# Count matrix of the edges: lane marks built by GpSimd and VectorE together, slot rows zeroed in another stage

## The chip, the cores and the metric

One Trainium2 chip, one core in use. The number is the device time of one execution in microseconds; the median of 3 runs of the kernel before is 2757.5 us (2757.32 to 2758.56).

## The reference, cut to what matters

The program is a four-layer graph network on 1250 nodes with 512 features and 20000 edges, each layer a graph part and a feed-forward part. What matters here is the matrix that counts the edges between each pair of nodes. The convolution of the first layer and the mean layers use it.

```python
deg = jax.ops.segment_sum(jnp.ones_like(dst2, dtype=h.dtype), dst2, num_segments=n)
out = jax.ops.segment_sum(msgs, dst2, num_segments=n)
neigh = jax.ops.segment_sum(feature[src], dst, num_segments=n)
agg = jax.ops.segment_sum(x[s], d, num_segments=n)
```

The first two lines are of the first layer, the third and the fourth of the third and the fourth layer's graph parts.

These sums over edges are products with one matrix A, where A[i, j] is the number of edges between node i and node j. The kernel computes A once, keeps a copy in DRAM and loads it again for the mean layers. The feed-forward parts are mixtures of 8 experts. Their rows are scattered to slots in DRAM (`x_slots`), which must hold zeros where no row goes, and `y_slots` past the part that the first mixture writes must hold zeros too.

## The kernel before, in words

The program is a sequence of stages. Each is a block in which every engine has its own queue, written out in order; a barrier stands between two stages, and after it GpSimd clears the semaphores of the stage before. The change touches two stages.

`sort_edges` (block at L197) puts the edges into an order by source tile of 125 nodes. It computes a position for each of the 20000 edges on VectorE, and GpSimd writes 157 groups of 128 records of 11 floats into `table` in DRAM by indirect DMA (L136). Beside this it normalizes the input (L467) and makes the first projection. SyncE's queue loads the inputs, feeds the rows of keys (L221), then, once GpSimd has filled the tile `blank` with zeros (L240), writes `blank` 14 times to `x_slots` (L225) and 5 times to `y_slots` (L230), 512 KB each, and then loads the weights of the next stages (L1081 to L1084).

`count_matrix` (block at L481) makes A. The sorted records are loaded as `recs`, 128 partitions by SC = 176 blocks by 11 floats: field 0 is the node's lane within its tile of 125, field 1 the other node. Each block is one matrix product over its 128 edges: stationary operand `w`, 128 x 125, with a one where the lane is (the lane marks), moving operand `hot`, 128 x 1250, with a one at the other node. VectorE makes both for each block by comparing a row of numbers (`iota16`) with the record's field, all in 16-bit floats, in three steps that follow each other: 500 columns of `hot` (L501), then `w` (L504), then the other 750 columns of `hot` (L505). `w` and `hot` have two buffers each. TensorE takes the blocks in pairs in a loop whose bounds are read at run time, one loop for each of the 10 tiles, three products per block of 500, 500 and 250 columns (L520), all with the same `w`. ScalarE copies a finished tile out of PSUM (L532) and SyncE's queue stores it (L487). GpSimd has nothing to do in this stage.

The order of the work around the count is set by VectorE's queue: L501 waits until the first product of the block two back has read its columns, L504 until that block's last product is done. The next stage is `convolutions` (its first products at L1113); it starts after the barrier, when the last tile's store has landed.

Of the kernel before, what the change touches and what calls it, by code (L numbers as in the profile page):

```python
# [5 lines left out]
F32 = mybir.dt.float32  # L6
BF16 = mybir.dt.bfloat16
F16 = mybir.dt.float16
# [37 lines left out]
def build(nc, a, out):  # L46
# [23 lines left out]
    with ctx:  # L70
# [69 lines left out]
        def sort_edges(rec, pos_i, loads, w1s, w_ld, hs, HID, pe_bounds):  # L140
# [34 lines left out]
            blank = sb("blank", [128, 2, D], F32, c)  # L175
# [14 lines left out]
            blank_made, blank_put = sem("blank_made"), sem("blank_put")  # L190
# [6 lines left out]
            with nc.Block() as block:  # L197
                @block.sync
                def _(sp):
# [22 lines left out]
                    sp.wait_ge(blank_made, 1)  # L222
                    v = x_slots.rearrange("(n u p) d -> n p u d", u=2, p=128)
                    for n in range(SLOT_TILES // 2):
                        sp.dma_start(v[n], blank[:]).then_inc(blank_put, 16)  # L225

                    v = y_slots.rearrange("(n u p) d -> n p u d", u=2, p=128)
                    reached = 2 * N // 256
                    for n in range(reached, SLOT_TILES // 2):
                        sp.dma_start(v[n], blank[:]).then_inc(blank_put, 16)  # L230
                    loads(sp)
                    sp.wait_ge(blank_put, 16 * (SLOT_TILES - reached))

                @block.gpsimd
                def _(pool):
                    nc.gpsimd.memset(fill[:], 0.0).then_inc(null_made, 1)
                    pool.wait_ge(null_made, 1)
                    nc.gpsimd.memset(fill[:, :, RW - 1:RW], -1.0)
                    nc.gpsimd.memset(fill[:, :, 0:1], -1.0).then_inc(null_made, 1)
                    nc.gpsimd.memset(blank[:], 0.0).then_inc(blank_made, 1)  # L240
                    pool.wait_ge(null_put, 16)
                    pool.wait_ge(ld_attr, 32)
                    scatter_records(pool, rec, pos_i, range(FULL + 1), put, ready)
                    pool.wait_ge(put, 16 * (FULL + 1))
# [224 lines left out]
        def count_matrix(Asb, edge_pairs):  # L469

            recs = sb("recs", [S, SC, RW], F32, c)
            w = sb("w", [S, 2, P], F16, c)
            hot = sb("hot", [S, 2, N], F16, c)
            iota16 = sb("iota16", [S, N], F16, c)
            zero = sb("zero", [S, 512], F16, c)
            C0 = COLS[0][1]
            ld, zeroed, w_made, hot_made, stored = (sem(n) for n in ("recs_loaded", "zeroed", "first_columns_made", "last_columns_made", "A_stored"))
            first_used = [sem(f"first_columns_used{h}") for h in range(2)]
            used = [sem(f"marks_used{h}") for h in range(2)]
            tile_done, tile_kept = sem("tile_done"), sem("tile_kept")  # L480
            with nc.Block() as block:  # L481
                @block.sync
                def _(sp):
                    sp.dma_start(recs[:], table.rearrange("(p c) w -> p c w", p=S)).then_inc(ld, 16)
                    for t in range(T):
                        sp.wait_ge(tile_kept, t + 1)
                        sp.dma_start(A_dram[:, t, :], Asb[:, t, :]).then_inc(stored, 16)  # L487
                    sp.wait_ge(stored, 16 * T)

                @block.vector  # L490
                def _(dve):
                    nc.vector.memset(zero[:], 0.0).then_inc(zeroed, 1)
                    nc.vector.tensor_copy(iota16[:], iota[:]).then_inc(zeroed, 1)
                    dve.wait_ge(zeroed, 2)
                    dve.wait_ge(ld, 16)
                    for n in range(SC):
                        h = n % 2
                        dst = recs[:, n, 1:2]
                        if n >= 2:
                            dve.wait_ge(first_used[h], n // 2)  # L500
                        nc.vector.tensor_scalar(hot[:, h, 0:C0], iota16[:, 0:C0], dst, None, ALU.is_equal)  # L501
                        if n >= 2:
                            dve.wait_ge(used[h], n // 2)
                        nc.vector.tensor_scalar(w[:, h], iota16[:, 0:P], recs[:, n, 0:1], None, ALU.is_equal).then_inc(w_made, 1)  # L504
                        nc.vector.tensor_scalar(hot[:, h, C0:N], iota16[:, C0:N], dst, None, ALU.is_equal).then_inc(hot_made, 1)  # L505

                @block.tensor
                def _(pe):
                    pe.wait_ge(zeroed, 1)
                    for t in range(T):  # L510
# [4 lines left out]
                        with pe.Fori(edge_pairs[t], edge_pairs[t + 1]) as n:  # L515
                            for h in range(2):
                                for j, (c0, cn) in enumerate(COLS):
                                    if j < 2:
                                        pe.wait_ge((w_made, hot_made)[j], n * 2 + (h + 1))
                                    last = nc.tensor.matmul(bank[0:P, 3 * (t % 2) + j, 0:cn], w[:, h], hot[:, h, c0:c0 + cn], start=False, stop=False, skip_group_check=True)  # L520
                                    if j == 0:
                                        last.then_inc(first_used[h], 1)
                                last.then_inc(used[h], 1)
# [1749 lines left out]
```

## Time and profile before

| | us |
|---|---|
| median of the runs | 2757.5 |
| profiled execution, its own time | 2758.61 |
| span of the profiled execution | 2756.8 |
| TensorE busy in it | 2013.4 (73%) |
| VectorE busy | 1429.3 (52%) |
| ScalarE busy | 689.5 (25%) |
| GpSimd busy | 613.3 (22%) |
| mean granted TensorE clock | 0.874 |

The span is the time from the first to the last instruction. The shares are means over many stages with different limits. PE is TensorE's products, PEld its loads of the stationary operand, DVE VectorE, ACT ScalarE, POOL GpSimd, SP SyncE; a "q" behind a name is that engine's instruction queue, so SPq is where SyncE's transfers are issued. L501 is line 501. Times in a row are microseconds, unless they are the mean or the min/median/max of a group, which are nanoseconds. "Idle before" in brackets is how long the engine stood still ahead of a row, and what ended that. Durations of successive VectorE instructions overlap, so what one costs is the distance from its start to the next start.

### The profile page before, as it was taken

The page shows a single profiled execution, that of the slowest core. Times are in us where ns is not written, and L with a number is a line of the kernel's source. Part 1 is how long each engine was busy: PE and PEld are TensorE (multiplying, and loading weights), DVE is VectorE, ACT ScalarE, POOL GpSimd, SP SyncE. Part 2 cuts the span into 40 slices and gives each one's busy share as a digit, 9 for nine tenths or more (in the row PEclk, how much of TensorE's full clock was granted, in tenths as well). Part 3 has the DMA queues.
Part 4 walks back from the last instruction along what each step waited for, and adds up shares of the span by engine and source line. Part 5 has one row for each costly group of instructions (what it writes and reads, how often), then busy time and mean ns, then how long its engine had stood idle before and what let it go on. Part 6 is the DMA issues. An engine that isn't in the chain of part 4 may idle for free. (4 is left out here: it accounts for less than half of the span.)

```text
span 2756.8 us, 28568 instructions
## 1 busy us (share of the span) xinstructions
PE 2013.4 (73%) x8181; PEld 1082.4 (39%) x8181; DVE 1429.3 (52%) x3087; ACT 689.5 (25%) x2542; POOL 613.3 (22%) x603
## 2 busy tenths in 40 slices
PE   5652798558397784988799999996471995599353
PEld 4642346446242221333344444332450452354342
DVE  8880792512578886877534755645216015502621
ACT  4421000122147883222102232330120100100120
POOL 1777000120326773776000000000101000000011
PEclk9996899579699996999899999988595997799576
DMA  6351110362536775777020000001452000000253
GB/s 96 76 186 29 44 54 10 106 227 99 166 87 196 218 215 134 212 208 192 19 61 8 1 1 1 1 1 34 164 197 94 2 0 21 35 0 0 100 187 108
DMA packets 142241, 247.42 MB, mean 90 GB/s; under 512 B 50633, under 2 KB 68907, under 8 KB 141496
## 3 DMA queue, kind: packets, MB, share of 16 engines
q0 software_dynamic: 51104, 113.76, 15.1%
q1 hardware_dynamic: 80796, 117.17, 13.3%
q10 hardware_dynamic: 10230, 15.14, 1.8%
q8 instruction: 53, 0.87, 0.1%
q14 instruction: 58, 0.48, 0.1%
HBM read 193.92 MB, written 52.01 MB: 89 GB/s over the span
## 5 line engine op out<-in xcount | busy, mean ns | idle before, releaser
L908 POOL DMA_INDIRECT x_slots<-xn,pos_i x40 | 47.5, 1187 | 1467.5 <-DVE pos_i L1032 926.8
L1921 DVE TENSOR_REDUCE mxp<-bank 125x1 f32<-125x500 f32 (+1 forms) x240 | 123.7, 584 | 160.4 <-PE bank L1803 160.4
L1584 PE MATMUL bank<-pv,w 128*125 128x512 f32 x352 | 189.1, 654 | 15.6 <-DVE pv L1614 15.6
L136 POOL DMA_INDIRECT edge_table<-rec,pos_i x157 | 166.3, 1059 | 105.9 <-DVE pos_i L440 55.6
L1409 PE MATMUL bank<-q,wT 125*128 x528 | 143.4, 388 | 54.7 <-DVE prod L1423 45.6
L1390 ACT ACTIVATE prod<-prod 128x64 f32<-128x64 f32 x704 | 171.0, 244 | 42.2 <-DVE prod L1423 41.2
L2010 PE MATMUL bank<-A,xn 125*128 125x500 f32 (+1 forms) x480 | 168.3, 512 | 1.8 <-PEq L547 1.8
L1565 POOL DMA_INDIRECT vg<-v_rows,idx x160 | 152.4, 952 | 66.4 <-issue 46.3
L1900 ACT ACTIVATE pT<-bank 125x500 f32<-125x500 f32 (+1 forms) x240 | 107.1, 521 | 207.7 <-PE bank L1816 207.7
L2045 DVE TENSOR_TENSOR tmp<-bank,bs 125x512 f32<-125x512 f32 x20 | 13.8, 691 | 280.1 <-PE bank L2020 280.1
L1812 PE MATMUL bank<-qT,kT 64*125 64x500 f32 (+1 forms) x480 | 137.9, 580 | 2.9 <-DVE rden L1962 2.9
L605 PE MATMUL bank<-ident,xn 125*128 125x125 f32 x160 | 30.1, 346 | 146.0 <-DVE xn L574 144.5
L1060 DVE TENSOR_TENSOR xs<-bank,b2b 128x512 f32 x51 | 35.3, 692 | 188.1 <-PE bank L954 188.1
L520 PE MATMUL bank<-hot,w 128*125 128x500 f16 x528 | 129.3, 372 | 4.4 <-DVE w L504 4.4
L1390 ACT ACTIVATION_READ_ACCUMULATOR prod<-prod 128x1 f32 x704 | 131.2, 186 | 0.0
L1614 DVE TENSOR_TENSOR pv<-vg,bank 128x512 f32<-128x512 f32 x176 | 119.5, 679 | 15.8 <-DMA vg<-v_rows,idx 15.8
L2010 PEld LDWEIGHTS bank<-A,xn 125*128 125x128 f32 x480 | 90.5, 189 | 79.4 <-issue 76.0
L947 PE MATMUL bank<-xT,w1s 128*128 128x128 f32 x816 | 108.4, 289 | 5.9 <-DMA w2s<-in_L_ffn_W_dram 3.6
L947 PEld LDWEIGHTS bank<-xT,w1s 128*128 128x128 f32 x816 | 103.5, 202 | 20.8 <-issue 16.6
L954 PE MATMUL bank<-w2s,xT 128*128 128x512 f32 x204 | 100.2, 615 | 12.2 <-ACT xT L980 12.2
L285 PE MATMUL bank<-bases,ohjT 125*128 x320 | 71.6, 367 | 50.3 <-DVE ohjT L414 50.3
L927 PE MATMUL bank<-ident,xT 128*128 128x128 f32 x216 | 35.3, 290 | 99.4 <-DVE xT L1052 99.4
(449 smaller groups left out, 3816.7 us busy)
## 6 DMA issues: line engine op xcount, KB each, us to landing
xs<-x_slots SPq DMA_DIRECT2D x32, 512.0 KB, 8.0
y_slots<-xs SPq DMA_DIRECT2D x51, 256.0 KB, 2.2
row<-edge_keys SPq DMA_DIRECT2D x20, 512.0 KB, 4.8
x_slots<-blank SPq DMA_DIRECT2D x14, 512.0 KB, 7.7
b2b<-in_L_ffn_b_dram SPq DMA_DIRECT2D x3, 2048.0 KB, 10.0
count_matrix<-A SPq DMA_DIRECT2D x10, 610.4 KB
A<-count_matrix SPq DMA_DIRECT2D x10, 610.4 KB
w1s<-in_L_ffn_W_dram SPq DMA_DIRECT2D x8, 512.0 KB, 10.2
```

The source lines that it names most:

```text
L136: nc.gpsimd.indirect_dma_start(out=table, out_offset=bass.IndirectOffsetOnAxis(ap=pos_i[0:lanes, n:n + 1], axis=0), in_=rec[0:lanes, n, :] ...
L520: last = nc.tensor.matmul(bank[0:P, 3 * (t % 2) + j, 0:cn], w[:, h], hot[:, h, c0:c0 + cn], start=False, stop=False, skip_group_check=True)
L947: last = nc.tensor.matmul(bank[:, g, 0:128], w1s[:, b, k, g * 128:(g + 1) * 128], xsT[:, k, :], start=(k == 0), stop=(k == K - 1))
L1390: last = nc.scalar.activation(v, v, ACT.Copy, accum_out=lg[:, n % CR, n // CR, h:h + 1])
L1409: last = nc.tensor.matmul(bank[:, h, :], wT[:, (2 * n + h) * S:(2 * n + h + 1) * S], qs[:, i, bass.ds(first, D)], start=(i == 0), stop=(i ...
L1565: nc.gpsimd.indirect_dma_start(out=vg[:, h * G + g, :], out_offset=None, in_=v_dram, in_offset=bass.IndirectOffsetOnAxis(ap=idx[:, h * G + ...
L1584: nc.tensor.matmul(y, w[:, h], pv[:, h], start=False, stop=False, skip_group_check=True).then_inc(used[h], 1)
L1614: nc.vector.tensor_tensor(pv[:, b].rearrange("p (h d) -> p h d", h=H), vg[:, h * G + g, :].rearrange("p (h d) -> p h d", h=H), p_of(n).uns ...
L1812: nc.tensor.matmul(bank[0:P, bank_of("p", m, t, j, h), 0:cn], kT[heads[h], m % 2, t * P:(t + 1) * P], qT[heads[h], m % 2, c0:c0 + cn], sta ...
L1900: nc.scalar.activation(pT[:, h, n % RB, c0:c0 + cn], bank[0:P, bank_of("p", m, t, j, h), 0:cn], ACT.Exp, scale=SCALE).then_inc(p_kept[h], 1)
L1921: nc.vector.tensor_reduce(mxp[:, h, t, j:j + 1], bank[0:P, bank_of("s", m, t, j, h), 0:cn], X, ALU.max).then_inc(reduced, 1)
L2010: last = nc.tensor.matmul(bank[:, g % 4, 0:cn], xn[:, s, k * 128:(k + 1) * 128], Asb[:, s, c0:c0 + cn], start=(s == 0), stop=(s == T - 1))
```

## The change

In `count_matrix` the lane marks of all 176 blocks get a place of their own (`w` is S x SC x P), and are made 16 blocks at a time, 11 batches: GpSimd subtracts the lane of each record from the row of numbers (2000 elements in each partition, 16-bit floats) into `w`, and VectorE compares that with zero, in place, in one instruction for the batch. The record's lanes are first copied to a dense 16-bit tile by VectorE (`lane16`). VectorE then makes only `hot` for each block, in the same two pieces of 500 and 750 columns, each with its own semaphores. TensorE waits once for each pair for the lane marks, and addresses `w` by the loop's register. `recs` is loaded by two transfers of 64 partitions. The zero tile `blank` and its 19 stores move from `sort_edges` into this stage; VectorE fills it, and the stores stand in SyncE's queue behind the load of `recs` and ahead of the stores of A.

```diff
@@ -172,7 +172,6 @@
             one_row = sb("one_row", [P, EC], F32, c)
             tot = sb("tot", [P, 4, T], F32, c)
             fill = sb("fill", [S, SC, RW], F32, c)
-            blank = sb("blank", [128, 2, D], F32, c)
             row = sb("row", [L, 2, 2, G * L], F16, c)
             keys16 = sb("keys16", [128, 2, 2 * L], F16, c)
             ohjT = sb("ohjT", [P, 2, G, L], F32, c)
@@ -187,7 +186,6 @@
             ohjT_made, looked, taken = sem("ohjT_made"), sem("looked_up"), sem("lookup_taken")
             null_made, null_put, ready = sem("null_made"), sem("null_put"), sem("pos_ready")
             keys_made, keys_put = sem("keys_made"), sem("keys_put")
-            blank_made, blank_put = sem("blank_made"), sem("blank_put")
             labelled = sem("nodes_labelled")
             put, lanes_turned, act_step = dma_sem("record_put"), sem("dst_turned"), sem("act_step")
             off_made, ohl_made, counted_in = sem("off_made"), sem("ohl_made"), sem("degrees_counted")
@@ -219,17 +217,7 @@
                         for h in range(2):
                             sp.wait_ge(row_free, b * 2 + (h + 1))
                             sp.dma_start(row[:, h], v[:, bass.ds(b * 2 + h, 1), :].rearrange("k a n -> k (a n)").partition_broadcast(L)).then_inc(row_ld[h], 16)
-                    sp.wait_ge(blank_made, 1)
-                    v = x_slots.rearrange("(n u p) d -> n p u d", u=2, p=128)
-                    for n in range(SLOT_TILES // 2):
-                        sp.dma_start(v[n], blank[:]).then_inc(blank_put, 16)
-
-                    v = y_slots.rearrange("(n u p) d -> n p u d", u=2, p=128)
-                    reached = 2 * N // 256
-                    for n in range(reached, SLOT_TILES // 2):
-                        sp.dma_start(v[n], blank[:]).then_inc(blank_put, 16)
                     loads(sp)
-                    sp.wait_ge(blank_put, 16 * (SLOT_TILES - reached))
 
                 @block.gpsimd
                 def _(pool):
@@ -237,7 +225,6 @@
                     pool.wait_ge(null_made, 1)
                     nc.gpsimd.memset(fill[:, :, RW - 1:RW], -1.0)
                     nc.gpsimd.memset(fill[:, :, 0:1], -1.0).then_inc(null_made, 1)
-                    nc.gpsimd.memset(blank[:], 0.0).then_inc(blank_made, 1)
                     pool.wait_ge(null_put, 16)
                     pool.wait_ge(ld_attr, 32)
                     scatter_records(pool, rec, pos_i, range(FULL + 1), put, ready)
@@ -468,41 +455,61 @@
 
         def count_matrix(Asb, edge_pairs):
 
+            B = 16
             recs = sb("recs", [S, SC, RW], F32, c)
-            w = sb("w", [S, 2, P], F16, c)
+            w = sb("w", [S, SC, P], F16, c)
+            lane16 = sb("lane16", [S, SC], F16, c)
             hot = sb("hot", [S, 2, N], F16, c)
             iota16 = sb("iota16", [S, N], F16, c)
             zero = sb("zero", [S, 512], F16, c)
+            blank = sb("blank", [128, 2, D], F32, c)
             C0 = COLS[0][1]
-            ld, zeroed, w_made, hot_made, stored = (sem(n) for n in ("recs_loaded", "zeroed", "first_columns_made", "last_columns_made", "A_stored"))
-            first_used = [sem(f"first_columns_used{h}") for h in range(2)]
-            used = [sem(f"marks_used{h}") for h in range(2)]
+            ld, zeroed, ranked, copied, off_made, w_made, stored = (sem(n) for n in ("recs_loaded", "zeroed", "iota_copied", "lanes_copied", "lane_distances_made", "lane_marks_made", "A_stored"))
+            hot_made = [sem(f"source_marks_made{j}") for j in range(2)]
+            used = [[sem(f"source_marks_used{j}{h}") for h in range(2)] for j in range(2)]
             tile_done, tile_kept = sem("tile_done"), sem("tile_kept")
+            blank_made, blank_put = sem("blank_made"), sem("blank_put")
             with nc.Block() as block:
                 @block.sync
                 def _(sp):
-                    sp.dma_start(recs[:], table.rearrange("(p c) w -> p c w", p=S)).then_inc(ld, 16)
+                    for rows_ in (slice(0, 64), slice(64, S)):
+                        sp.dma_start(recs[rows_], table.rearrange("(p c) w -> p c w", p=S)[rows_]).then_inc(ld, 16)
+                    sp.wait_ge(blank_made, 1)
+                    blanks = [x_slots.rearrange("(n u p) d -> n p u d", u=2, p=128)[n] for n in range(SLOT_TILES // 2)]
+                    blanks += [y_slots.rearrange("(n u p) d -> n p u d", u=2, p=128)[n] for n in range(2 * N // 256, SLOT_TILES // 2)]
+                    for n, rows_ in enumerate(blanks):
+                        sp.dma_start(rows_, blank[:]).then_inc(blank_put, 16)
                     for t in range(T):
                         sp.wait_ge(tile_kept, t + 1)
                         sp.dma_start(A_dram[:, t, :], Asb[:, t, :]).then_inc(stored, 16)
+                    sp.wait_ge(blank_put, 16 * len(blanks))
                     sp.wait_ge(stored, 16 * T)
+
+                @block.gpsimd
+                def _(pool):
+                    pool.wait_ge(ranked, 1)
+                    pool.wait_ge(copied, 1)
+                    for n in range(0, SC, B):
+                        nc.gpsimd.tensor_tensor(w[:, n:n + B], iota16[:, 0:P].unsqueeze(1).to_broadcast([S, B, P]),
+                                                lane16[:, n:n + B].unsqueeze(2).to_broadcast([S, B, P]), ALU.subtract).then_inc(off_made, 1)
 
                 @block.vector
                 def _(dve):
                     nc.vector.memset(zero[:], 0.0).then_inc(zeroed, 1)
-                    nc.vector.tensor_copy(iota16[:], iota[:]).then_inc(zeroed, 1)
-                    dve.wait_ge(zeroed, 2)
-                    dve.wait_ge(ld, 16)
+                    nc.vector.memset(blank[:], 0.0).then_inc(blank_made, 1)
+                    nc.vector.tensor_copy(iota16[:], iota[:]).then_inc(ranked, 1)
+                    dve.wait_ge(ranked, 1)
+                    dve.wait_ge(ld, 32)
+                    nc.vector.tensor_copy(lane16[:], recs[:, :, 0:1].rearrange("p c a -> p (c a)")).then_inc(copied, 1)
                     for n in range(SC):
                         h = n % 2
-                        dst = recs[:, n, 1:2]
-                        if n >= 2:
-                            dve.wait_ge(first_used[h], n // 2)
-                        nc.vector.tensor_scalar(hot[:, h, 0:C0], iota16[:, 0:C0], dst, None, ALU.is_equal)
-                        if n >= 2:
-                            dve.wait_ge(used[h], n // 2)
-                        nc.vector.tensor_scalar(w[:, h], iota16[:, 0:P], recs[:, n, 0:1], None, ALU.is_equal).then_inc(w_made, 1)
-                        nc.vector.tensor_scalar(hot[:, h, C0:N], iota16[:, C0:N], dst, None, ALU.is_equal).then_inc(hot_made, 1)
+                        if n % B == 0:
+                            dve.wait_ge(off_made, n // B + 1)
+                            nc.vector.tensor_scalar(w[:, n:n + B], w[:, n:n + B], 0.0, None, ALU.is_equal).then_inc(w_made, B // 2)
+                        for j, (c0, c1) in enumerate(((0, C0), (C0, N))):
+                            if n >= 2:
+                                dve.wait_ge(used[j][h], n // 2)
+                            nc.vector.tensor_scalar(hot[:, h, c0:c1], iota16[:, c0:c1], recs[:, n, 1:2], None, ALU.is_equal).then_inc(hot_made[j], 1)
 
                 @block.tensor
                 def _(pe):
@@ -513,14 +520,15 @@
                         for j, (c0, cn) in enumerate(COLS):
                             nc.tensor.matmul(bank[0:P, 3 * (t % 2) + j, 0:cn], zero[:, 0:P], zero[:, 0:cn], start=True, stop=False, skip_group_check=True)
                         with pe.Fori(edge_pairs[t], edge_pairs[t + 1]) as n:
+                            pe.wait_ge(w_made, n + 1)
                             for h in range(2):
                                 for j, (c0, cn) in enumerate(COLS):
                                     if j < 2:
-                                        pe.wait_ge((w_made, hot_made)[j], n * 2 + (h + 1))
-                                    last = nc.tensor.matmul(bank[0:P, 3 * (t % 2) + j, 0:cn], w[:, h], hot[:, h, c0:c0 + cn], start=False, stop=False, skip_group_check=True)
-                                    if j == 0:
-                                        last.then_inc(first_used[h], 1)
-                                last.then_inc(used[h], 1)
+                                        pe.wait_ge(hot_made[j], n * 2 + (h + 1))
+                                    last = nc.tensor.matmul(bank[0:P, 3 * (t % 2) + j, 0:cn], w[:, bass.ds(n * 2 + h, 1), :].rearrange("p a n -> p (a n)"),
+                                                            hot[:, h, c0:c0 + cn], start=False, stop=False, skip_group_check=True)
+                                    if j != 1:
+                                        last.then_inc(used[min(j, 1)][h], 1)
 
                         nc.tensor.matmul(bank[0:P, 7, 0:2], zero[:, 0:P], zero[:, 0:2], start=True, stop=True).then_inc(tile_done, 1)
 
```

## Rows read from the trace of the kernel before

**Rows 1.** windows: stretch, busy us (instructions) by engine, PE clock, DMA share, GB/s
```profile
285.00:290.50 5.50, 1.30 (x3) 0.52 (x3) 0.94 (x2) 0.00 (x0) 0.00 (x0) 0.50 0.54 185
358.00:424.00 66.00, 65.98 (x282) 30.73 (x281) 65.62 (x262) 5.30 (x12) 0.00 (x0) 1.00 0.12 44
```

**Rows 2.** waits, 280 to 440: waiter <- releaser, total us, times, longest
```profile
PEld bank L520 <- DVE w L504: 42.5, 156, 5.0
PEld bank L520 <- DVE hot L505: 26.5, 148, 0.2
...
DVE w L504 <- PE bank L520: 0.4, 2, 0.2
```

**Rows 3.** timeline, one period of VectorE: start us, us, engine, line
```profile
298.25 0.26 DVE L504 TENSOR_SCALAR w<-iota,recs 128x125 f16<-128x125 f16 x1
298.41 0.41 DVE L505 TENSOR_SCALAR hot<-iota,recs 128x750 f16<-128x750 f16 x1
298.74 0.35 DVE L501 TENSOR_SCALAR hot<-iota,recs 128x500 f16<-128x500 f16 x1
298.99 0.26 DVE L504 TENSOR_SCALAR w<-iota,recs 128x125 f16<-128x125 f16 x1
```

**Rows 4.** timeline of VectorE while the granted clock was 0.50
```profile
293.49 0.26 DVE L504 TENSOR_SCALAR w<-iota,recs 128x125 f16<-128x125 f16 x1 [0.20 <-PE bank L520]
...
294.51 0.26 DVE L504 TENSOR_SCALAR w<-iota,recs 128x125 f16<-128x125 f16 x1 [0.18 <-PE bank L520]
```

**Rows 5.** windows of the count's matmuls in that stretch (PE, PEld, clock, DMA)
```profile
293.60:294.10 0.50, 0.50 (x3) 0.25 (x2) 0.50 0.00 0
```

**Rows 6.** groups by shape on GpSimd: busy us, mean ns of one
```profile
L236 POOL MEMSET fill<- 128x1936 f32 x1 | 1.7, 1711 | 0.7 <-POOL above L116 0.7
...
L116 POOL TENSOR_SCALAR_AFFINE_SELECT below<-ones 128x128 f32<-128x128 f32 x1 | 0.3, 301 | 0.0
L116 POOL TENSOR_SCALAR_AFFINE_SELECT above<-ones 128x128 f32<-128x128 f32 x1 | 0.3, 285 | 0.0
L113 POOL MEMSET ones<- 128x128 f32 x1 | 0.2, 194 | 0.0
```

**Rows 7.** timeline at the start: GpSimd's fill beside two VectorE instructions
```profile
4.38 1.71 POOL L236 MEMSET fill<- 128x1936 f32 x1 [0.69 <-POOL above L116]
4.82 0.19 DVE L363 MEMSET one_row<- 125x160 f32 x1
...
4.93 1.24 DVE L364 CAST iota<-iota 128x125 f16<-128x125 f32 x1
```

**Rows 8.** timeline of the stretch 204.9 to 211: normalization beside the record scatter
```profile
204.95 5.15 DVE L467 TENSOR_SCALAR xn<-x,mv,std 125x512 f32<-125x512 f32 x10
...
205.64 1.21 POOL L136 DMA_INDIRECT edge_table<-rec,pos_i  x1 [0.30 <-issue]
```

**Rows 9.** groups by shape on VectorE: the same operation elsewhere, a memset, a copy
```profile
L574 DVE TENSOR_SCALAR xn<-x,mv,std 125x512 f32<-125x512 f32 x50 | 23.3, 543 | 0.2
...
L360 DVE MEMSET cols_i<- 128x512 int32 x1 | 0.5, 485 | 1.1 <-PEq L108 1.1
...
L394 DVE COPY rec<-bank 128x160 f32<-128x160 f32 x1 | 0.4, 433 | 0.0
```

**Rows 10.** timeline: SyncE's queue issues the last five blank stores
```profile
195.49 6.89 SPq L230 DMA_DIRECT2D y_slots<-blank  x5
```

**Rows 11.** DMA issues: KB each, median us from issue to landing
```profile
y_slots<-blank SPq DMA_DIRECT2D x5, 512.0 KB, 9.0
```

**Rows 12.** timeline, GpSimd's longest pause in the scatter
```profile
224.29 0.98 POOL L136 DMA_INDIRECT edge_table<-rec,pos_i  x1 [2.97 <-issue]
```

**Rows 13.** one line of TensorE's queue in the sorting stage, ns min/median/max
```profile
L279 PEldq FUSED_REGOPS  x160: 46/46/46, 55.1 to 185.7; - x160
```

**Rows 14.** timeline: the count's first and last compares
```profile
290.53 0.35 DVE L501 TENSOR_SCALAR hot<-iota,recs 128x500 f16<-128x500 f16 x1 [4.48 <-DMA recs<-edge_table]
...
423.19 0.43 DVE L505 TENSOR_SCALAR hot<-iota,recs 128x750 f16<-128x750 f16 x1
```

## The prediction

> **What bounds the kernel now.** I read the windows of the count first: from 358 to 424 us VectorE is busy 65.62 of 66.00 us, and TensorE's busy time looks just as full, but its clock is granted in full and its ends are modelled, so that column can't say who is late [rows 1]. The waits can: the loads of `w` on TensorE wait 42.5 us for the lane marks (L504) and 26.5 us for the second piece of `hot` (L505) [rows 2]. VectorE sets the pace. The timeline gives its price list, taken from start to start because the instructions overlap: L504 to L505 298.25 to 298.41, 0.16 us (0.165 with what the rounding leaves of the block); L505 to L501 0.33; L501 to L504 0.25 to 0.26. A block is 0.75 us, 298.99 - 298.25 = 0.74 as rounded [rows 3], and 176 of them are 132 us. That agrees with the ends of the stream: it starts at 290.53 and its last compare ends at 423.19 + 0.43 = 423.62, 133.1 us [rows 14]. TensorE's own need is seen only in the first microseconds, where the granted clock is 0.50 (1.2 GHz) and VectorE waits for it: one block in 294.51 - 293.49 = 1.02 us [rows 4, 5]. At the full clock (2.4 GHz) that is 0.51 us.
>
> So a stage of 133 us, with VectorE saturated, TensorE needing 176 x 0.51 = 90 us, and GpSimd without work. The stage stands between two barriers: what it gains or loses goes to the total one to one.
>
> **What the change removes.** One L504 in each block: 176 x 0.165 = 29 us. What is left of a block is 0.26 + 0.33 = 0.59 us, 103.8 us for 176.
>
> **What it adds on VectorE.** The batch compare has 2000 elements, 16-bit, the form of L501 and L505. From 0.26 us for 500 and 0.33 for 750 [rows 3], with 0.165 for 125, the line is 0.13 us + 0.26 ns per element: 0.65 us, 11 times 7.2 us. One cast of 176 lanes with a stride: the copy of 160 elements at L394 took 0.43 [rows 9], taken 0.4, with 0.1 for the extra semaphore step. The memset of `blank`, 1024 elements: L360 took 0.485 for 512 [rows 9], so about 0.95 us; with the cast of the row of numbers it lies in the 4.48 us that VectorE stands waiting for `recs` [rows 14], and costs nothing. If that cover went it would cost 0.95.
> VectorE alone then needs 103.8 + 7.2 + 0.5 = 111.5 us against 133.1. With nothing else in the way this is 21.6 us less, and TensorE (90 us) doesn't limit it.
>
> **What it adds on GpSimd.** Eleven subtractions with two inputs of 2000 elements. No such operation is in this trace. The nearest rows: a fill of 1936 elements 1.711 us, of 128 elements 0.194, so 0.84 ns per element written and 0.09 fixed; a select with one input over 128 elements 0.285 us (and 0.301), so 1.55 ns per element, of which a read is 0.71 [rows 6]. Two reads and a write: 2.25 ns x 2000 + 0.09 = 4.6 us. Lower bound: as cheap as a fill, 1.8 us. Upper bound: by the 301 ns, 2.5 ns per element, 5.1 us. I take 4.6, since it is the only one that counts both reads. On this term alone the Trainium skill has a direct price (GPSIMD Engine Reference, section 3.1): 4,497 ns for a two-input add of 2048 fp32 elements, which makes an estimate of 4.4 us here; by it the sum below would be 2 us smaller.
>
> **Does GpSimd's work lie beside VectorE's, or in its way?** This decides the sign. At the start of the program GpSimd fills 1936 elements from 4.38 to 6.09. VectorE's small memset at 4.82 takes 0.19 beside it. Its cast of 125 elements, started at 4.93, takes 1.24 us and ends at 6.17, just after the fill [rows 7], where L504, as small, takes 0.26 [rows 3]. So an instruction of the fast one-source kind waits until GpSimd's whole instruction is over. The other way round, during ten back-to-back L467, GpSimd's descriptor work takes 1.21 instead of 0.98 us, and L467 goes at 5.15 / 10 = 0.515 us each against 23.3 / 50 = 0.466 elsewhere [rows 8, 9, 12]: both lose, and GpSimd does get its turn in a packed stream. L501, L505 and the new compare are of the kind that was held: one tensor input, and 0.26 ns per element. The rule of the Trainium skill behind this (SBUF — State Buffer, Who interferes with whom) is that VectorE in a two-port mode and GpSimd take a shared port pair for a whole instruction and the other fully blocks. By that rule, the trace agrees, at 1.24 us for a 0.26 us cast.
>
> If so, the two engines' times add up, whichever goes first: GpSimd has no waits between its batches, so it may run them all ahead while VectorE stands, or take turns. 11 x 4.6 = 50.6 us.
>
> **The sum.** 0.5 + 50.6 + 103.8 + 7.2 = 162.1 us against 133.1: **+29.0 us**. TensorE's 90 us stay hidden.
>
> **The smaller parts.** The split load of `recs`: same bytes, two issues; VectorE had `recs` after 4.48 us of waiting, and I take no change; bounds -0.5 and +3 (if one half of the partitions is slower, or the blanks crowd in; they are behind it in the same queue). The 19 blank stores in the count: 19 issues at 6.89 / 5 = 1.38 us [rows 10] hold SyncE's queue for 26 us, so the first store of A may be some 7 us late; nobody waits for it until the end of the stage, over 80 us later: nothing. Their removal from the sorting stage: GpSimd's 157 scatters end that stage, and these don't wait for SyncE; there is one pause of 2.97 us instead of 0.30 at 224.29 [rows 12], while the last blank was issued by 195.49 + 6.89 = 202.4 and these land in 9.0 us [rows 10, 11], so I put it down to something else: nothing, bound -2.7 if it does go. The removed memset on GpSimd lies at the start, where GpSimd waits for the first positions: nothing. TensorE's register arithmetic for `w`: 46 ns per product with a computed address [rows 13], 3 per block 0.14 us in its queue, ahead of 0.51 us of products: hidden; uncovered it would be 0.14 x 176 = 25 us. A few more semaphores to clear: below 0.5 us. The last tile's copy, store and barrier stay.
>
> 2758.6 + 29.0 = 2787.6 for the profiled execution; the median stood 1.1 below it, so **2786 us**.
>
> **Rivals.**
> *Free overlap* (the other sign). GpSimd's arithmetic doesn't hold VectorE: the rows show a fill and descriptor writes, not a subtraction that reads. Then only the first batch is waited for: 0.5 + 4.6 + 111.0 = 116.1, -17.0 us, 2740; with the pause gone 2738. For it: scatter and L467 lost only 0.05 us per instruction beside each other. Against it: the cast that was held for the whole fill. It decides if what GpSimd adds to VectorE's stream falls below 21.6 us in all, 1.96 us for each batch.
> *Cheap differences.* They hold VectorE, but last 1.8 to 2.3 us: 111.5 + 20 to 25 = 131 to 137 us, -2 to +4, about 2758. For it: 16-bit inputs of which one is a repeated row and the other a repeated number. Against it: the select's 1.55 ns for one input only.
> *Waits cool TensorE.* If batches and blocks alternate, TensorE stands about 4.6 us before each batch. At 293.5 us, after a pause, it ran at half clock and took 1.02 us per block [rows 4, 5]. Some 3.3 us at that rate give 3.3 blocks instead of 5.6, 2.3 x 0.59 = 1.4 us, ten times 14 us: 2800. The same place has the case that the batch compare runs at a quarter of that speed (0.13 + 2000 x 1.04 ns = 2.2 instead of 0.65 us, +17): 2803. Against the first: with GpSimd running all ahead there is one pause and not ten.
>
> **How the numbers follow.** My forecast 0.60, free overlap 0.22, cheap differences 0.09, cooling or a slow compare 0.09. The range runs from 2738, to take in free overlap, to 2800; the likeliest case's own range is 2768 (3.1 us per batch, midway to the lower bound) to 2794 (5.1 us and 1 to 2 us at the load). What this kernel's measurement can tell from no change is about 0.2%, 5.5 us. Slower: 0.60 + 0.09 and a little of the cheap case, 0.70. Within: 0.06. Faster: 0.22 and the rest, 0.24.
>
> **What would show it.** In the profile of the changed kernel: 11 subtractions on GpSimd with a mean near 4.6 us; instructions of L501's and L505's kind that last as long as a subtraction, 4 us and not 0.35, up to 11 of them, or a wait of VectorE of up to 50 us for the first batch; the stage's stream 162 us long; between the holds, blocks at 0.59 us; TensorE waiting for `hot` and no longer for `w`. It is wrong if the compares keep 0.35 and 0.42 us while a subtraction is under way (free overlap, 116 us), if the subtraction takes 2 us, or if TensorE's granted clock falls to 0.50 between batches. The scatter's pause tells of the blanks.

## The result, and the profile after

The changed kernel takes 2784.82 us (median of 4 runs, 2783.82 to 2786.41) against 2757.41 before: a ratio of 1.0100, 95% interval 1.0083 to 1.0118. It is 27 us slower, where +29 was forecast. The profiled execution has a span of 2784.6 us, 27.8 more than before.

The two barriers around the count tell how much of that lies there. These rows are the timeline of the changed kernel behind the count: the last store of A, and the first products of the next stage.

```profile
450.93 0.25 SPq L484 DMA_DIRECT2D count_matrix<-A  x1
458.20 11.98 PEld L1121 LDWEIGHTS bank<-hs,A 125*125 125x125 f32 x82 [8.82 <-issue]
458.23 12.03 PE L1121 MATMUL bank<-hs,A 125*125 125x128 f32 x81 [8.72 <-PEq L472]
```

And in the kernel before:

```profile
432.88 22.33 PE L1113 MATMUL bank<-hs,A 125*125 125x128 f32 x181 [8.67 <-PEq L481]
```

The next stage began at 432.88 and begins at 458.23 now: 25.3 of the 27.8 us had come in by then. The stages after it are unchanged in their code.

The groups by shape between 280 and 470 us show what ran in the stage (busy us, mean ns, idle before; they answer to [rows 6, 9] and to the compares of [rows 3]).

```profile
L512 DVE TENSOR_SCALAR hot<-iota,recs 128x750 f16<-128x750 f16 x176 | 85.7, 487 | 1.2 <-PE bank L528 1.1
L512 DVE TENSOR_SCALAR hot<-iota,recs 128x500 f16<-128x500 f16 x176 | 76.9, 437 | 2.3 <-PE bank L528 2.0
...
L493 POOL TENSOR_TENSOR w<-iota,lane 128x2000 f16<-128x2000 f16 x11 | 39.4, 3615 | 13.2 <-DVE lane L503 13.2
...
L508 DVE TENSOR_SCALAR w<-w 128x2000 f16<-128x2000 f16 x11 | 10.6, 967 | 3.8 <-POOL w L493 3.8
...
L499 DVE MEMSET blank<- 128x1024 f32 x1 | 0.9, 912 | 0.2 <-issue 0.2
...
L503 DVE CAST lane<-recs 128x176 f16<-128x176 f32 x1 | 0.3, 314 | 5.5 <-DMA recs<-edge_table 5.5
```

Eleven subtractions of 3.6 us, 39.4 us in all. The compares of 500 columns have a mean of 437 ns and those of 750 of 487, where the same groups of the kernel before have 349 and 416:

```profile
L505 DVE TENSOR_SCALAR hot<-iota,recs 128x750 f16<-128x750 f16 x176 | 73.2, 416 | 0.0
L501 DVE TENSOR_SCALAR hot<-iota,recs 128x500 f16<-128x500 f16 x176 | 61.4, 349 | 4.5 <-DMA recs<-edge_table 4.5
```

There are a few very long ones among short ones. The timeline shows them in order of their starts, rows of VectorE (DVE) and of GpSimd (POOL), from the head of the stage on:

```profile
292.86 0.31 DVE L503 CAST lane<-recs 128x176 f16<-128x176 f32 x1 [5.47 <-DMA recs<-edge_table]
...
293.33 3.52 POOL L493 TENSOR_TENSOR w<-iota,lane 128x2000 f16<-128x2000 f16 x1 [13.23 <-DVE lane L503]
...
296.81 3.52 POOL L493 TENSOR_TENSOR w<-iota,lane 128x2000 f16<-128x2000 f16 x1
...
296.96 3.91 DVE L508 TENSOR_SCALAR w<-w 128x2000 f16<-128x2000 f16 x1 [3.78 <-POOL w L493]
...
300.30 3.96 POOL L493 TENSOR_TENSOR w<-iota,lane 128x2000 f16<-128x2000 f16 x1
...
300.79 3.60 DVE L512 TENSOR_SCALAR hot<-iota,recs 128x500 f16<-128x500 f16 x1
...
304.32 3.67 DVE L512 TENSOR_SCALAR hot<-iota,recs 128x750 f16<-128x750 f16 x1
...
307.74 3.63 POOL L493 TENSOR_TENSOR w<-iota,lane 128x2000 f16<-128x2000 f16 x1
...
307.91 3.60 DVE L512 TENSOR_SCALAR hot<-iota,recs 128x500 f16<-128x500 f16 x1
```

The first batch compare waited 3.78 us for its subtraction. When it started at 296.96, GpSimd had gone straight on to the second batch (296.81), and it took 3.91 us for 0.67 us of work. The compare behind it, 500 columns, took 3.60 us, the next 3.67: each ends just behind the end of a subtraction. So it goes on to the last batch: one VectorE instruction for each subtraction from the second on, ten in all, and a plain wait for the first. It is the picture of the cast at 4.93 us [rows 7], ten times over. GpSimd gives way too, but by less: the subtraction beside which the held batch compare at last ran took 3.96 us (at 300.30), where one alone takes 3.52, and those that meet a compare of 500 or 750 columns take 3.56 to 3.63. The windows of the changed kernel (stretch, busy us of PE, PEld, DVE, ACT, POOL, granted clock, DMA share, GB/s) give the cost:

```profile
293.00:330.00 37.00, 5.95 (x12) 1.87 (x12) 33.22 (x11) 0.00 (x0) 36.66 (x11) 0.50 0.65 250
334.00:338.00 4.00, 4.00 (x13) 2.55 (x12) 2.90 (x9) 0.00 (x0) 0.00 (x0) 0.50 0.00 0
338.00:342.00 4.00, 3.87 (x21) 2.33 (x20) 3.89 (x13) 0.00 (x0) 0.00 (x0) 1.00 0.00 0
```

From 293 to 330 us both engines look busy (33.22 and 36.66 us of 37), VectorE has 11 instructions there (the cast of the lanes and the ten held ones), TensorE gets 12 products, and its clock is granted at 0.50. A busy share counts a held instruction as work. After the subtractions, TensorE needs until about 338 us to get its clock back.

The waits of the stage, to set beside [rows 2]:

```profile
PEld bank L528 <- issue: 57.9, 81, 18.1
PE bank L528 <- DVE hot L512: 41.3, 15, 17.5
...
PEld bank L528 <- DVE hot L512: 13.3, 4, 3.3
...
DVE w L508 <- POOL w L493: 3.8, 1, 3.8
DVE hot L512 <- PE bank L528: 3.1, 11, 0.3
```

TensorE no longer waits for `w`. It waits 41.3 us for `hot`: 17.5 us in one piece before its first product (the load of the records, the first subtraction and the first held instructions), and nearly all of the rest while VectorE was held.

### The profile page after: what moved, and what is told of

It reads as the page before. It is cut to its first block and busy times, and to the rows that moved or that the text cites. A ratio compares the mean times of both kernels' runs of the same rounds, so it can differ in the third digit from the quotient of the medians.

```text
span 2784.6 us, 28696 instructions
## 1 busy us (share of the span) xinstructions
PE 1999.9 (72%) x8181; PEld 1089.4 (39%) x8181; DVE 1445.5 (52%) x2924; ACT 689.6 (25%) x2542; POOL 655.7 (24%) x613
## 5 line engine op out<-in xcount | busy, mean ns | idle before, releaser
L2053 DVE TENSOR_TENSOR tmp<-bank,bs 125x512 f32<-125x512 f32 x20 | 13.8, 691 | 279.5 <-PE bank L2028 279.5
L528 PE MATMUL bank<-hot,w 128*125 128x500 f16 x528 | 114.5, 358 | 44.2 <-DVE hot L512 41.3
L512 DVE TENSOR_SCALAR hot<-iota,recs 128x500 f16<-128x500 f16 x352 | 139.4, 462 | 3.5 <-PE bank L528 3.1
L1389 POOL DMA_INDIRECT x<-k_rows,idx x100 | 95.9, 959 | 56.2 <-issue 28.7
```

The lines of the kernel that those rows point to most:

```text
L512: nc.vector.tensor_scalar(hot[:, h, c0:c1], iota16[:, c0:c1], recs[:, n, 1:2], None, ALU.is_equal).then_inc(hot_made[j], 1)
```

## The experiments

The times are ratios to runs of the kernel before on the same chip (medians there were 2760.3 to 2762.0 us). The runs of one kernel lie up to 0.4% apart, so intervals are near 0.2%; where an effect is smaller, I read the stage in the trace: from the first instruction of the count (VectorE's memset of `zero`) to the start of ScalarE's copies of the last tile. That stretch is 139.2 us before and 164.2 us in the changed kernel, +25.0.

### The two halves of the change

Only the blank stores and the split load, in the kernel before:

```diff
-                    sp.dma_start(recs[:], table...).then_inc(ld, 16)
+                    for rows_ in (slice(0, 64), slice(64, S)):
+                        sp.dma_start(recs[rows_], ...).then_inc(ld, 16)
+                    sp.wait_ge(blank_made, 1)
+                    for n, rows_ in enumerate(blanks):
+                        sp.dma_start(rows_, blank[:]).then_inc(blank_put, 16)
```

> The kernel before, with only the blank stores, their memset on VectorE and the split load of the records moved into the count. In the changed kernel the records were there at 292.86 us, in the one before at 290.53. If the split load or the blanks behind it delay the records: 2.3 us slower, about 2759.7, with the first compare near 292.8. Rival: the delay has another cause (or is a difference between executions): 2757.4, first compare near 290.5. The pause of 2.97 us in the scatter stays in both.

Measured 1.0001 (0.9992 to 1.0011): no change that can be timed. The first compare of its timeline:

```profile
292.39 0.35 DVE L498 TENSOR_SCALAR hot<-iota,recs 128x500 f16<-128x500 f16 x1 [5.16 <-DMA recs<-edge_table]
```

The stretch is 141.2 us, +2.1. The traces agree with each other: the records are used at 292.4 to 292.9 in the four traces with the split load and at 290.1 to 291.3 in the eight that load them at once. So the head costs about 2 us; the ratio can't contradict 2 us, nor show it. Whether it is the split or the stores behind it in the queue, no run separates. The pause in the scatter stays as well (2.98 us at 224.40 here, 2.97 in the changed kernel), so it isn't the blanks'.

Only the lane marks, with stores and load as before (the same lines the other way round):

> The changed kernel's lane marks, with the blank stores and the single load of the records as before. If the blanks and the split load cost 2.3 us at the head: 2782.5. Rival, that they cost nothing: 2784.8. In both the eleven subtractions take 39.4 us and each holds one VectorE instruction.

Measured 1.0080 (1.0064 to 1.0097), the stretch 162.3 us, +23.1 and 1.9 less than with the blanks. GpSimd's group is the same, 39.4 us, 3615 ns. The marks make the loss; the blanks and the load are its last 2 us.

### Is it the hand-over, or the two engines beside each other?

GpSimd does the eleven subtractions beside the kernel before, into a tile that nobody reads:

```diff
+                @block.gpsimd
+                def _(pool):
+                    pool.wait_ge(copied, 1)
+                    for n in range(0, SC, 16):
+                        nc.gpsimd.tensor_tensor(aside[:, n:n + 16], ..., ALU.subtract).then_inc(off_made, 1)
```

> The kernel before, with the eleven subtractions of GpSimd beside it, written to a tile that nobody reads (and the cast of the lanes on VectorE, 0.4 us). Nothing waits for them. Theory, a subtraction and a VectorE compare exclude each other for their whole length: 11 x 3.6 + 0.4 = 40 us slower, 2797, and eleven compares of about 3.7 to 4 us. Rival, the holds in the changed kernel come from the marks that the two engines hand over (or from the wait for them): about 2758.

Measured 1.0128 (1.0111 to 1.0145), some 35 us; the stretch is +37.7. No instruction of VectorE depends on GpSimd here, and yet its timeline reads

```profile
309.33 3.60 DVE L513 TENSOR_SCALAR hot<-iota,recs 128x500 f16<-128x500 f16 x1
312.85 3.51 DVE L516 TENSOR_SCALAR w<-iota,recs 128x125 f16<-128x125 f16 x1
316.28 3.72 DVE L517 TENSOR_SCALAR hot<-iota,recs 128x750 f16<-128x750 f16 x1
```

and the subtractions' group

```profile
L497 POOL TENSOR_TENSOR aside<-iota,lane 128x2000 f16<-128x2000 f16 x11 | 38.8, 3564 | 11.7 <-DVE lane L507 11.7
```

The dependence is not needed. Standing beside each other is enough, which ends the rival. The length of the hold is the subtraction's, whatever the VectorE instruction is: 3.51 us for `w` (0.26 otherwise), 3.60 for 500 columns, 3.72 for 750.

The same with a fill of 2000 elements, `nc.gpsimd.memset(aside[:, n:n + 16], 0.0)`:

> As the run with the subtractions aside, with a fill of the same 2000 16-bit elements in place of each: it writes and does not read. Theory, any GpSimd instruction holds the fast compare: a fill of 1936 fp32 elements took 1.71 us, so 11 x 1.77 + 0.4 = 20 us slower, 2777 (2768 if 16-bit elements are filled at twice the rate). Rival, only GpSimd's reads hold it: 2758.

Measured 1.0056 (1.0038 to 1.0074), about 15 us, the stretch +17.9. Its group, and three of VectorE's instructions:

```profile
L497 POOL MEMSET aside<- 128x2000 f16 x11 | 20.9, 1945 | 11.4 <-DVE lane L506 11.4
```

```profile
299.15 1.87 DVE L516 TENSOR_SCALAR hot<-iota,recs 128x750 f16<-128x750 f16 x1
300.94 1.92 DVE L512 TENSOR_SCALAR hot<-iota,recs 128x500 f16<-128x500 f16 x1
302.78 1.83 DVE L515 TENSOR_SCALAR w<-iota,recs 128x125 f16<-128x125 f16 x1
```

An instruction of GpSimd that only writes holds the fast compare as well, for its own, shorter length. A 16-bit element costs it as much as an fp32 one (1.95 us for 2000, with what it waits itself, against 1.71 for 1936 [rows 6]). Per microsecond of GpSimd's work, 37.7 / 38.8 = 0.97 and 17.9 / 20.9 = 0.86 us are lost (0.95 and 0.83 without the 0.9 and 0.6 us by which the first compare started later than in the kernel before, for the load and the added cast). What is not lost is about VectorE's own short work in each turn.

### Does the taking of turns cost anything?

```diff
-                            dve.wait_ge(off_made, n // B + 1)
+                            dve.wait_ge(off_made, SC // B)
```

> The changed kernel, but VectorE waits for all eleven subtractions before its first batch compare, so no two instructions of the two engines meet. Theory, what is exclusive just adds up and the order doesn't matter: within 3 us of the changed kernel (2785), with one wait of 39 us and no held compare. Rival, the taking of turns costs something of its own (hand-overs, TensorE at half clock between batches): 5 to 10 us faster, 2775 to 2780.

Measured 1.0102 (1.0083 to 1.0121), the stretch 165.4 us against 164.2.

```profile
L512 DVE TENSOR_SCALAR hot<-iota,recs 128x500 f16<-128x500 f16 x176 | 60.9, 346 | 2.3 <-PE bank L528 2.0
...
L493 POOL TENSOR_TENSOR w<-iota,lane 128x2000 f16<-128x2000 f16 x11 | 38.3, 3523 | 12.9 <-DVE lane L503 12.9
...
L508 DVE TENSOR_SCALAR w<-w 128x2000 f16<-128x2000 f16 x11 | 7.4, 674 | 38.6 <-POOL w L493 38.6
```

With nothing held (means of 346 ns and 674 ns, as alone) and one wait of 38.6 us, the time is the same. The rival, 5 to 10 us faster, is out. What can't be shared adds up, in any order.

### Why a block takes 0.64 us and not 0.59

Once the subtractions are over, the changed kernel's timeline of VectorE is regular:

```profile
405.42 0.67 DVE L508 TENSOR_SCALAR w<-w 128x2000 f16<-128x2000 f16 x1
406.01 3.75 DVE L512 TENSOR_SCALAR hot<-iota,recs 128x500 f16<-128x500 f16 x12
410.09 6.32 DVE L512 TENSOR_SCALAR hot<-iota,recs 128x500 f16<-128x500 f16 x20 [0.33 <-PE bank L528]
416.33 0.67 DVE L508 TENSOR_SCALAR w<-w 128x2000 f16<-128x2000 f16 x1
```

A batch compare every 416.33 - 405.42 = 10.91 us, where 16 x 0.59 + 0.65 = 10.09 was forecast. The periods before it are shorter; over all nine, from 341.75 to 438.18 us, the mean is 10.71. I gave TensorE's operand two fixed places:

```diff
-w[:, bass.ds(n * 2 + h, 1), :].rearrange("p a n -> p (a n)"),
+w[:, h, :],
```

> The changed kernel with TensorE's stationary operand at two fixed places of the marks, as before, in place of an address computed from the loop's register. The products then use the marks of the first two blocks for all. Blocks go at 0.63 us after the last subtraction, where 0.59 was forecast. If the six address computations in each pair of blocks lengthen TensorE's loop: 0.59 us per block again, 6 to 7 us faster, 2778. Rival, the extra comes from the loop's branch at the pair's end and VectorE's waits on the block two back: 0.63 as now, 2785.

Measured 1.0072 (1.0053 to 1.0091); the stretch is 4.2 us shorter, 160.0. The same view:

```profile
402.93 0.67 DVE L508 TENSOR_SCALAR w<-w 128x2000 f16<-128x2000 f16 x1
...
413.53 0.67 DVE L508 TENSOR_SCALAR w<-w 128x2000 f16<-128x2000 f16 x1
...
424.09 0.67 DVE L508 TENSOR_SCALAR w<-w 128x2000 f16<-128x2000 f16 x1
```

424.09 - 413.53 = 10.56 us, and 10.43 in the mean of its nine periods (340.77 to 434.65 us). So about 0.3 us per batch are the computed addresses, and from the end of the last subtraction to the last compare it takes 112.2 us instead of 116.0. The expectation of 0.59 per block missed by the rest. The address arithmetic that I had called hidden isn't: with less work per block on VectorE, TensorE's queue is next in line.

The floor, the kernel before with the marks made once for two blocks and never again:

> The kernel before with the lane marks of the first two blocks made once and never again (all products use them), so VectorE makes only the moving operand, two compares for each block, and nothing else is added anywhere. It is the floor for any way of taking the marks off VectorE. With fixed addresses a batch of 16 blocks took 10.56 us in the changed kernel, where 10.09 was forecast. If the rest of the excess comes from TensorE's loop over pairs (its branch) and VectorE's waits on it: about 0.61 us for each block, 108 us for the stream against 133.1, 25 us faster, 2736. Rival, it comes from the batch compare that interrupts the stream: 0.59 per block, 104 us, 29 us faster, 2732.

Measured 0.9904 (0.9888 to 0.9921), 26.5 us faster; the stretch is 116.0 us, 23.2 less. The ratio alone lies between the two expectations, the trace is with the first. Its VectorE:

```profile
380.40 0.34 DVE L503 TENSOR_SCALAR hot<-iota,recs 128x500 f16<-128x500 f16 x1
380.66 0.41 DVE L506 TENSOR_SCALAR hot<-iota,recs 128x750 f16<-128x750 f16 x1
380.99 0.33 DVE L503 TENSOR_SCALAR hot<-iota,recs 128x500 f16<-128x500 f16 x1
...
385.45 0.35 DVE L503 TENSOR_SCALAR hot<-iota,recs 128x500 f16<-128x500 f16 x1 [0.29 <-PE bank L521]
```

It is 0.59 us per block within a tile (380.40 to 380.99), but between 300 and 400 us only 328 compares start, so 0.61 us per block and 9.80 us for 16 blocks, where 9.44 was forecast. The last row shows where the rest goes: a wait for TensorE at the start of nearly every tile, 1 us behind the three products with zeros that open it (they start at 384.48 us here). The wait of 0.33 us at 410.09 us in the changed kernel's timeline is the same one: its three products start at 409.12. In the kernel before these starts were covered, since VectorE was slower: 16 blocks take 12.04 us there, and 16 x 0.75 is 12.0.

16 blocks at 9.80 us and a batch compare at 0.59 (its start to the next start, 405.42 to 406.01) would be 10.39 us. It is 10.43 with fixed and 10.71 with computed addresses, in the means. So of the 0.62 us above the forecast 0.28 are the addresses, 0.36 the starts of tiles and the loop, and 0.04 come with the batch compare in the stream (0.17 in the later periods, at 10.56), which itself costs 0.06 less than it was priced at.

### Other engines for the marks

VectorE alone, in batches of 16, with one two-input compare `tensor_tensor(..., ALU.is_equal)`, nothing on GpSimd:

> The lane marks in batches of 16 blocks made by VectorE alone, in one two-input compare of 2000 elements each, nothing on GpSimd; blanks and load as before. A two-input compare of 1000 16-bit elements took 1.20 us in the sorting stage, so about 2.3 us for 2000, 11 x 2.3 = 25 us, plus 176 x 0.63 = 111: 136 to 137 us against 133, 2 to 4 us slower than before, about 2761 to 2763. If batching alone paid and GpSimd were all that spoiled the change, it would be faster than before by more than 5 us.

Measured 1.0035 (1.0022 to 1.0047), about 10 us slower than before, the stretch +9.7. The compares cost what was expected:

```profile
L503 DVE TENSOR_TENSOR w<-iota,lane 128x2000 f16<-128x2000 f16 x11 | 24.6, 2235 | 0.1
```

but TensorE stands during each one, and in some of the batches its clock then falls. Two windows around one (columns as above):

```profile
342.00:344.00 2.00, 0.90 (x6) 0.40 (x4) 2.00 (x2) 0.00 (x0) 0.00 (x0) 1.00 0.00 0
...
346.00:348.00 2.00, 2.00 (x8) 1.37 (x7) 1.08 (x3) 1.03 (x3) 0.00 (x0) 0.50 0.00 0
```

At 346 to 348 us the clock is 0.50, and VectorE has to wait 1.05 us for TensorE at its end. 16 blocks with their batch compare take about 13.8 us where the clock fell, and 12.0 to 12.5 where it did not. The expectation had no term for that.

ScalarE has nothing to do in the count but the copies. It makes the absolute value of number minus lane for each block, and one minus that, cut off at zero, for 8 blocks at once:

```diff
+                        for g in range(B):
+                            last = nc.scalar.activation(off[:, m % 2, g], iota16[:, 0:P], ACT.Abs, bias=away[:, m * B + g:m * B + g + 1])
+                        last.then_inc(off_made, 1)
+                        act.wait_ge(off_made, m + 1)
+                        nc.scalar.activation(w[:, m * B:(m + 1) * B], off[:, m % 2], ACT.Relu, bias=1.0, scale=-1.0).then_inc(w_made, B // 2)
```

> The lane marks made by ScalarE, which stands idle in the count: per block the absolute value of number minus lane, then for 8 blocks in one instruction one minus that, cut off at zero. Nothing on GpSimd; blanks and load as before; the copies of finished tiles stand between the batches of marks, placed for tiles as full as these. VectorE only makes the moving operand. If only GpSimd shares something with VectorE: no compare held, first product after about 4 us for the first batch, then 176 x 0.63 = 111 us: 115 against 133, 18 us faster than before, 2739 to 2742. Rival, ScalarE's order or its pace (0.43 us per block, plus the copies) holds TensorE back: at most 5 us faster.

Measured 0.9951 (0.9933 to 0.9969), 13.5 us faster than before and some 40 us faster than the changed kernel; the stretch is 124.7 us, -14.4.

```profile
L505 DVE TENSOR_SCALAR hot<-iota,recs 128x750 f16<-128x750 f16 x176 | 73.0, 415 | 0.8 <-PE bank L521 0.8
...
L505 DVE TENSOR_SCALAR hot<-iota,recs 128x500 f16<-128x500 f16 x176 | 60.9, 346 | 6.6 <-PE bank L521 6.3
L549 ACT ACTIVATE off<-iota,away 128x125 f16<-128x125 f16 x176 | 53.3, 392 | 62.2 <-DVE away L499 62.2
...
L541 ACT ACTIVATE w<-off 128x1000 f16<-128x1000 f16 x22 | 22.8, 1037 | 2.0
```

The compares have a mean of 346 and 415 ns: nothing is held while ScalarE is busy 82% of the time between 295 and 395 us. The wait for the first batch, 3.4 us, was in the expectation. What is missing to its 18 us: the blocks go at 0.65 us with computed addresses (16 take 10.34 us), where 0.63 was expected, 2.7 us in all, and the records came 0.8 us later than in the kernel before. With batches of 4 at the same place:

> The marks on ScalarE again, in batches of 4 blocks instead of 8. With 8, VectorE stood 3.4 us at the head for the first batch, and ScalarE was busy 8 to 9 us of 10. With 4 the first marks come 1.2 + 0.5 us earlier or so, and the 44 batch instructions cost ScalarE 22 x 0.1 to 0.2 us more: if the head decides, 1.5 to 2 us faster than with 8; if ScalarE's pace decides, as much slower.

Measured 0.9947 (0.9931 to 0.9964), not to be told from 8; the wait at the head is 1.87 us instead of 3.44, and the stretch is 122.3, 2.4 less, of which 1.2 are only that the records came earlier in that execution. Both beat both kernels. They put ScalarE's tile copies at places that fit tiles as equally full as these; with all edges in one tile ScalarE would wait for a tile whose marks stand behind the wait. A version for any input has to let ScalarE read the tile bounds, as TensorE does; that wasn't tried.

## Why the prediction was right, point by point

- *VectorE bounds the count, and what it loses goes to the total one to one.* Held: +25.3 us at the next barrier, of 27.8.
- *Whether GpSimd's arithmetic holds VectorE's fast compares.* This set the sign. It was read from one cast of 1.24 us [rows 7], and the runs with work aside show it without any dependence. *Free overlap* falls with them.
- *The two engines' times add up in any order.* Shown by the run that takes no turns. The predicted picture, up to eleven instructions as long as a subtraction, is what the timeline has: ten, and a wait for the first.
- *The price of a subtraction.* Mis-sized: 4.6 us forecast, 3.52 (alone) to 3.6 measured, 11.2 us less in the sum (39.4 for 50.6). So the second read was priced too high (or the 16-bit inputs are read faster; the runs don't separate these). The estimate of 4.4 us from the Trainium skill (GPSIMD Engine Reference, section 3.1) is nearer and also too high; both of this one's inputs are 16-bit and repeated, the page's figure is for two fp32 tensors.
- *The rest of VectorE's stream, 111.0 us.* Mis-sized: 448.7 - 332.7 = 116.0 us pass between the last subtraction and the last compare, and by then only the ten held instructions had been done besides. Their own 3.3 us lay inside the turns, so the remaining work was forecast at 107.7 and took 8.3 more. Of that, about 4 us are the computed addresses, which the prediction called hidden by TensorE's products (it priced them at 25 us uncovered), some 2 us are the four blocks at half clock (from 334 to 338 us, 1.04 us each). The rest, over 2 us, goes with the starts of tiles. For these the sum had no term: it compared TensorE's 90 us with VectorE's stream as totals, and at each tile's start TensorE is behind.
- *The load of the records.* Forecast as no change with a bound of +3; it is about +2.
- *The blanks.* The stores take 15.27 + 6.41 us of SyncE's queue in the count (26 were forecast) and nobody waits; the memset of 0.91 us lies under the load; the scatter's pause stays, as forecast.
- *Waits cool TensorE.* The clock stayed at 0.50 through all eleven turns, so there was one recovery and not ten. The mechanism is real all the same, in the run with VectorE's batches.

Put together: 0.5 + 39.4 + 116.0 = 155.9 us against the forecast 162.1, +2.3 at the load and the rest of the way to 27.8 in stages that weren't touched. The total came within 2 us because two errors, -11.2 and +5.0, and the load cancel in part: that closeness is luck. The direction did not depend on them.

## What to carry to other kernels

Before work goes to an idle GpSimd, look at what VectorE runs at that moment: here its fast one-input instructions on SBUF took turns with GpSimd's, each held for the whole length of a subtraction or a fill, so microseconds on GpSimd cost VectorE nearly as many, and the idle engine is not free. VectorE's other forms were not tried beside GpSimd. A single too-long row in the profile (a 125-element cast of 1.24 us beside a fill) was enough to see it beforehand. ScalarE had the same idle time in this stage and no such tie, and the same marks made there turned a loss of 27 us into a gain of 13.

## What the runs showed that was not expected

A turn is exactly one GpSimd instruction, and in the stream of long subtractions VectorE gets one instruction in each. The own time of a short one costs nothing visible (VectorE's starts at 309.33, 312.85 and 316.28 are 3.52 and 3.43 us apart, and a subtraction alone takes 3.52); that of a batch compare does, 0.44 us of its 0.59. TensorE's clock fell to 0.50 behind a pause of about 2.2 us in some batches of the VectorE version and not in others, with the same work. And a removed 0.165 us per block moved the bound in part to two places that looked free, TensorE's address arithmetic (about 0.3 us per 16 blocks) and the products with zeros that open each tile (0.36 us per 16 blocks with the loop, where it was 0.04 in the kernel before).
